# Two transposing groups moved ahead of the first down product in a pipelined transformer block

## The chip, the cores and the metric

One core of a Trainium2 chip. The metric is device time in microseconds of one execution, the median of several runs; lower is better.

## The reference

16 sequences of 512 tokens, width 512, 16 heads of 32. Shortened:

```python
x = x + attention(layernorm(x), Wqkv, bqkv, Wo, bo)     # masked softmax, 16 heads
y = layernorm(x)                                        # all 8192 tokens
scores = sigmoid(y @ router_w.T)                        # 32 experts, top 4 of 3 groups
out = sum over 4 chosen experts: w * (silu(y @ W_gate[e]) * (y @ W_up[e])) @ W_down[e]
shared = silu(y @ shared_gate.T) * (y @ shared_up.T) @ shared_down.T
x = x + out + shared
```

## The kernel before

A first stage goes over the 16 sequences in 18 turns, a second runs the experts. A turn has 126 slots, and every engine walks through the same slots and does in each what is listed for it. In turn i, TensorE works on the score products of sequence i-1 (scores, scores_T), on the projections of sequence i, and on out product, router and shared feed-forward of sequence i-2. These last ones, with the transposes of the normed input of sequence i+1 (xT), are the dense work; `GROUPS` gives its order as (kind, number, slots). It goes through three PSUM banks in turn, so a group waits until the one three places before it has been read. Turns 0 and 2 to 15 use `GROUPS`. A product is split in three: hi x hi, lo x hi, hi x lo, so ScalarE writes a hi half (xT_hi, hT_hi) and VectorE the lo half (xT_lo, hT_lo). A down product takes hT piece by piece, and the last piece is made in the slot behind the last up product. ScalarE's exponentials of scores_T lie in odd slots up to 109, and the transposes of the denominators (L628) in slot 111 wait for all of them.

Of the kernel before, what the change touches and what calls it, by code (L numbers as in the profile page):

```python
# [61 lines left out]
          + [("v", 0, 4)] + [g for t in range(1, TT) for g in (("v", t, 4), ("x2T", t - 1, 1))]  # L62
          + [("x2T", TT - 1, 1), ("router", 0, 4)]
          + [(w, j, 4) for j in range(IB) for w in ("gate", "up")]
          + [("down", 0, 4), ("xT", 0, 1), ("xT", 1, 1), ("down", 1, 4), ("xT", 2, 1), ("xT", 3, 1)]
          + [("down", t, 4) for t in range(2, TT)])

GROUPS_1 = ([g for m in range(HG) for w in ("q", "k") for g in ((w, m, 4), ("none", 0, 4))]
# [1604 lines left out]
```

How the kernel before makes its waits and increments, by code:

```python
def need(eng, sem, count):  # L218
    if not isinstance(count, int) or count > 0:
        eng.wait_ge(sem, count)
# [18 lines left out]
        @block.gpsimd  # L240
        def _(pool):
            pool.memset(c["ident"][:, :], 0.0)
            pool.memset(c["maskrow"][:, :], 0.0)
            pool.memset(c["before"][:, :], 1.0)
            pool.memset(c["zeros"][:, :, :], 0.0).then_inc(zeroed, 1)
            pool.wait_ge(zeroed, 1)
            pool.affine_select(out=c["ident"][:, :], in_=c["ident"][:, :], compare_op=ALU.not_equal, fill=1.0,
                               base=0, pattern=[[-1, P]], channel_multiplier=1)
            tri = c["maskrow"][:, SEQ - P:SEQ]
# [17 lines left out]
        @block.vector  # L267
        def _(dve):
            dve.wait_ge(made, 1)
            dve.tensor_copy(c["tok"][:, :], c["tok_i"][:, :])
            dve.tensor_copy(c["eoff"][:, :], c["eoff_i"])
            empty = c["zeros"][0:E, 0:2, :].rearrange("e a n -> e (a n)")[:, 0:2 * CAPP].rearrange("e (s w) -> e s w", w=2)
            dve.tensor_copy(empty[:, :, 0], c["fill_i"].rearrange("e c p -> e (c p)"))
# [87 lines left out]
        def done_wait(eng, kind, m, s):  # L361
            eng.wait_ge(done[kind], number(kind, m, s))
# [1 line left out]
        def bank_wait(eng, kind, m, s):  # L364
            if kind == "out":
                eng.wait_ge(x1_ready, s * TT + m + 1)
            elif kind == "xT":
                eng.wait_ge(xT_ready, s * TT + m + 1)
            elif kind in ("q", "k"):
                eng.wait_ge(qk_read, number(kind, m, s) * 2)
            elif kind == "v":
```

## Time and profile before

| | |
|---|---|
| time, median of 3 runs | 2357.84 us (2354.3 to 2362.52) |
| profiled execution, its time / its span | 2342.3 us / 2340.6 us |
| TensorE matmul busy | 2171.2 us (93%) |
| ScalarE busy | 1636.1 us (70%) |
| VectorE busy | 1508.6 us (64%) |
| GpSimd busy | 1032.8 us (44%) |
| granted TensorE clock, mean | 0.978 |

Busy time of pipelined matmuls overlaps idle time only roughly: a stream of 128x512 matmuls starts one every 0.22 us, while each is shown as 0.38 us long. So what counts in the timeline is the distance from start to start, and the bracket with an idle time and its releaser. PE is TensorE, PEld its weight loads, ACT ScalarE, DVE VectorE.

### The profile page before, as it was taken

The page shows a single profiled execution, that of the slowest core. Times are in us where ns is not written, and L with a number is a line of the kernel's source. Part 1 is how long each engine was busy: PE and PEld are TensorE (multiplying, and loading weights), DVE is VectorE, ACT ScalarE, POOL GpSimd, SP SyncE. Part 2 cuts the span into 40 slices and gives each one's busy share as a digit, 9 for nine tenths or more (in the row PEclk, how much of TensorE's full clock was granted, in tenths as well). Part 3 has the DMA queues.
Part 4 walks back from the last instruction along what each step waited for, and adds up shares of the span by engine and source line. Part 5 has one row for each costly group of instructions (what it writes and reads, how often), then busy time and mean ns, then how long its engine had stood idle before and what let it go on. Part 6 is the DMA issues. An engine that isn't in the chain of part 4 may idle for free. (4 is left out here: it accounts for less than half of the span.)

```text
span 2340.6 us, 42190 instructions
## 1 busy us (share of the span) xinstructions
PE 2171.2 (93%) x13932; PEld 1139.9 (49%) x13932; DVE 1508.6 (64%) x5014; ACT 1636.1 (70%) x4025; POOL 1032.8 (44%) x1495
## 2 busy tenths in 40 slices
PE   7578999999999999999999999999998887999997
PEld 3234444444444444444444444444444444666664
DVE  4645666666767676666666667676667664767664
ACT  5688686867777878786868777777777524666664
POOL 3233134434344343434344343434342635777785
PEclk9799999999999999999999999999999997999999
DMA  7022222222222222222222222222212125999996
GB/s 235 16 53 61 56 74 58 72 58 78 62 71 65 68 71 63 75 68 65 64 64 64 64 64 64 64 64 64 64 46 82 29 99 166 248 247 248 244 249 130
DMA packets 158362, 222.40 MB, mean 95 GB/s; under 512 B 37824, under 2 KB 91168, under 8 KB 158144
## 3 DMA queue, kind: packets, MB, share of 16 engines
q1 hardware_dynamic: 129472, 177.58, 25.2%
q0 software_dynamic: 28672, 42.12, 8.8%
q8 instruction: 111, 1.82, 0.3%
q14 instruction: 107, 0.88, 0.1%
HBM read 112.65 MB, written 56.46 MB: 72 GB/s over the span
## 5 line engine op out<-in xcount | busy, mean ns | idle before, releaser
L745 ACT ACTIVATE junk<-junk,nmax 128x512 f32<-128x512 f32 (+3 forms) x1024 | 574.1, 570 | 160.1 <-DVE nmax L1046 157.9
L1046 DVE CUSTOM_DVE_ANT_0 junk<-scores,maskrow 128x512 f32<-128x512 f32 (+3 forms) x1024 | 464.9, 486 | 214.0 <-PE scores L591 185.8
L735 ACT ACTIVATE probs<-scores_T 128x512 f32<-128x512 f32 x640 | 376.4, 605 | 45.4 <-PE scores_T L608 45.3
L1211 POOL TENSOR_SCALAR_AFFINE_SELECT probs<-probs 128x256 f32<-128x256 f32 x512 | 194.5, 416 | 340.0 <-ACT probs L735 339.6
L1219 POOL DMA_INDIRECT slots_dram<-rec,idx x256 | 262.8, 1026 | 116.3 <-issue 80.7
L591 PE MATMUL scores<-stack_k,stack_q 96*128 96x512 f16 (+3 forms) x1024 | 249.0, 304 | 47.5 <-DVE nmax L1046 47.4
L608 PE MATMUL scores_T<-stack_q,stack_k 97*128 97x512 f16 (+3 forms) x1024 | 246.9, 303 | 31.4 <-ACT probs L735 27.5
L1204 POOL TENSOR_TENSOR split_q<-glu,split_q 128x512 f16<-128x512 f32 x64 | 76.9, 1202 | 390.6 <-ACT split_q L685 390.6
L745 ACT ACTIVATION_READ_ACCUMULATOR junk<-junk,nmax 128x1 f32 x1024 | 212.5, 207 | 0.0
L213 PE MATMUL dense<-xT_hi,wqkv_hi 128*128 128x512 f16 x512 | 197.0, 385 | 1.5 <-DVE xT_lo L1017 1.5
L214 PE MATMUL dense<-xT_lo,wqkv_hi 128*128 128x512 f16 x512 | 196.2, 383 | 0.0
L215 PE MATMUL dense<-xT_hi,wqkv_lo 128*128 128x512 f16 x512 | 195.8, 382 | 0.0
L608 PEld LDWEIGHTS scores_T<-stack_q,stack_k 97*128 97x128 f16 x1024 | 92.9, 98 | 168.2 <-ACT probs L735 75.6
L591 PEld LDWEIGHTS scores<-stack_k,stack_q 96*128 96x128 f16 x1024 | 97.1, 99 | 158.9 <-DVE nmax L1046 69.7
L1314 POOL DMA_INDIRECT out<-ex_y,ex_sidx x96 | 153.2, 1596 | 43.6 <-issue 25.6
L1017 DVE SCALAR_TENSOR_TENSOR xT_lo<-dense,xT_hi 128x512 f16<-128x512 f32 x128 | 87.8, 690 | 114.2 <-ACT xT_hi L674 114.2
L1294 POOL DMA_INDIRECT ex_xg<-x2n_dram,ex_gidx x96 | 129.0, 1344 | 72.8 <-PE scores L1339 36.2
L617 PE MATMUL o_ps<-probs,v 128*32 128x512 f32 (+3 forms) x2048 | 151.1, 435 | 1.2 <-POOL probs L1211 0.9
L1186 POOL TENSOR_SCALAR mv<-mv 128x1 f32<-128x1 f32 x128 | 29.8, 233 | 234.6 <-DVE mv L830 233.1
L685 ACT ACTIVATE glu<-dense,bqk 128x512 f32<-128x512 f32 x128 | 89.6, 700 | 55.4 <-PE dense L215 53.5
L703 ACT ACTIVATE glu<-dense 128x512 f32<-128x512 f32 x64 | 38.7, 604 | 109.7 <-PE dense L215 109.7
L213 PE MATMUL dense<-sdT_hi,hT_hi 128*128 128x512 f16 x256 | 97.5, 381 | 17.8 <-DVE hT_lo L1038 17.6
(284 smaller groups left out, 5451.3 us busy)
## 6 DMA issues: line engine op xcount, KB each, us to landing
stack_q<-split_q SPq DMA_DIRECT2D x384, 64.0 KB, 2.0
stack_k<-split_k SPq DMA_DIRECT2D x384, 64.0 KB, 2.1
out<-xres SPq DMA_DIRECT2D x67, 256.0 KB, 3.1
x2n<-in_x SPq DMA_DIRECT2D x64, 256.0 KB, 3.7
xres<-in_x SPq DMA_DIRECT2D x64, 256.0 KB, 3.0
x2n_dram<-x2n SPq DMA_DIRECT2D x16, 1024.0 KB, 4.3
stack_q<-in_W_gate SPq DMA_DIRECT2D x16, 512.0 KB, 3.7
stack_q<-in_W_up SPq DMA_DIRECT2D x16, 512.0 KB, 5.3
```

The source lines that it names most:

```text
L213: pe.matmul(out, w[0], x[0], start=start, stop=False)
L214: pe.matmul(out, w[0], x[1], start=False, stop=False)
L215: return pe.matmul(out, w[1], x[0], start=False, stop=stop)
L591: last = pe.matmul(bank[:, at:at + cols], c["stack_q"][0:SROWS, hg, h, qt * P:(qt + 1) * P], c["stack_k"][0:SROWS, hg, h, 0:cols], start=T ...
L608: last = pe.matmul(bank[:, at:at + cols], c["stack_k"][0:SROWS + 1, hg, h, kt * P:(kt + 1) * P], c["stack_q"][0:SROWS + 1, hg, h, kt * P:k ...
L617: last = pe.matmul(bank[h * HD:(h + 1) * HD, kt * P:SEQ], loaded(kt, h), c["probs"][:, h, PCOL[kt]:PCOL[kt] + n], start=kt == 0, stop=kt = ...
L735: act.activation(to, at, ACT.Exp, scale=SCALE / (QS * QS)).then_inc(exp_done, 1)
L745: last = act.activation(x, x, ACT.Exp, scale=-1.0, bias=c["nmax"][:, hg % 2, m:m + 1], accum_out=c["sums"][:, hg % 2, m:m + 1])
L1046: last = dve.tensor_tensor_reduce(out=c["junk"][:, JUNK_AT[f], at:at + cols], in0=ps["scores"][f % 2][:, at:at + cols], in1=c["maskrow"][: ...
L1211: last = pool.affine_select(out=blk, in_=blk, compare_op=ALU.is_ge, fill=0.0, base=0, pattern=[[0, 2], [1, P]], channel_multiplier=-1)
L1219: pool.indirect_dma_start(out=a["slots"], out_offset=bass.IndirectOffsetOnAxis(ap=c["idx"][:, t, k:k + 1], axis=0), in_=c["rec"][:, t, k, ...
L1314: pool.indirect_dma_start(out=to, out_offset=bass.IndirectOffsetOnAxis(ap=e_["sidx"][q][:, ch:ch + 1], axis=0), in_=of, in_offset=None, co ...
```

## The change

Only the order of the dense groups behind the last up product changes. The slots of everything else stay, those of the exponentials, the denominators and the step that makes the last piece of hT (slot 105) too.

```diff
           + [(w, j, 4) for j in range(IB) for w in ("gate", "up")]
-          + [("down", 0, 4), ("xT", 0, 1), ("xT", 1, 1), ("down", 1, 4), ("xT", 2, 1), ("xT", 3, 1)]
+          + [("xT", 0, 1), ("xT", 1, 1), ("down", 0, 4), ("xT", 2, 1), ("down", 1, 4), ("xT", 3, 1)]
           + [("down", t, 4) for t in range(2, TT)])
```

| slots | 105 | 106 | 107 | 108 | 109 | 110 | 111 | 112 to 114 | 115 | 116 |
|---|---|---|---|---|---|---|---|---|---|---|
| before | down 0 | down 0 | down 0 | down 0 | xT 0 | xT 1 | down 1 | down 1 | xT 2 | xT 3 |
| after | xT 0 | xT 1 | down 0 | down 0 | down 0 | down 0 | xT 2 | down 1 | down 1 | xT 3 |

## Rows read from the trace of the kernel before

**Rows 1.** Timeline of TensorE, 1076.5 to 1091.5 us: start, length, instruction, idle before.

```profile
1081.82 0.39 PE L213 MATMUL dense<-sdT_hi,hT_hi 128*128 128x512 f16 x1 [0.69 <-DVE hT_lo L1038]
...
1083.53 0.39 PE L213 MATMUL dense<-sdT_hi,hT_hi 128*128 128x512 f16 x1 [0.66 <-DVE hT_lo L1038]
...
1085.54 0.63 PE L628 MATMUL scores_T<-ident,att 128*128 128x128 f32 x4
```

**Rows 2.** Timeline of ScalarE, the same stretch.

```profile
1082.12 0.63 ACT L719 ACTIVATE hT_hi<-glu 128x512 f16<-128x512 f32 x1
...
1084.32 1.07 ACT L735 ACTIVATE probs<-scores_T 128x512 f32<-128x512 f32 x2
1085.28 0.60 ACT L674 ACTIVATE xT_hi<-dense 128x512 f16<-128x512 f32 x1
...
1086.46 0.60 ACT L674 ACTIVATE xT_hi<-dense 128x512 f16<-128x512 f32 x1
...
1088.50 0.40 ACT L745 ACTIVATE junk<-junk,nmax 128x128 f32<-128x128 f32 x1 [0.95 <-DVE nmax L1046]
```

## The prediction, made before the result was known

> Behind the last up product TensorE is held by ScalarE, which is some 3 us late there and works without a pause until about 1087.5 us. In the sequence shown TensorE loses time twice, 0.69 and 0.66 us, because the low half of h (hT_lo), made from ScalarE's hT_hi, isn't there for pieces 2 and 3 of the first down product [rows 1]. The old order lets the transposed denominators start at 1085.54 [rows 1], just behind the end of the last exponentials at 1084.32 + 1.07 = 1085.39 [rows 2].
>
> The change puts two transposing groups ahead of the first down product. That gives h_lo more time, so both waits, 1.35 us a sequence, should largely go. But nothing is removed: ScalarE's two copies of those groups (starts at 1085.28 and 1086.46, 0.60 us each and about 0.5 apart when back to back) move from behind the last exponentials to ahead of them [rows 2]. TensorE needs all exponentials before it transposes the denominators, and these stay in their slot. By my order of ScalarE's queue the exponentials end at about 1085.4 + 1.0 = 1086.4, the denominators start at 1086.5 in place of 1085.54, and TensorE has no work to fill that time, since everything ahead of them is the same in both orders. So the wait is not lost but moved, and grows by about 1 us a sequence. ScalarE soon idles (0.95 us before 1088.50 [rows 2]), so nothing is given back later. Fourteen turns use this list with down products: 14 x 0.95 = 13 us, less a few where ScalarE is less late; I take 10.
>
> The strongest way to the other side: if ScalarE is less late in most turns than in this one, the exponentials still end in time, the 1.35 us are saved and the kernel takes 2357.84 - 14 x 1.35 = about 2339 us.
>
> I predict 2368 us, range 2350 to 2376; chances: faster by over 0.3% 0.17, within 0.3% 0.27, slower by over 0.3% 0.56.

## The result: 12 us slower

The new order takes 2371.28 us (median of 6 runs, 2369.2 to 2372.83). The kernel before took 2359.9 us over its 6 runs (2354.3 to 2362.52). The ratio is 1.0051, 95% interval 1.0041 to 1.0061, so +12 us, or 10 to 14.

The page of the profile after. The first line is the span, then busy time by engine, then one group of part 5 (busy time, mean ns of one, idle time before it and its releaser).

```profile
span 2369.6 us, 42190 instructions
PE 2178.4 (92%) x13932; PEld 1141.6 (48%) x13932; DVE 1507.9 (64%) x5014; ACT 1638.2 (69%) x4025; POOL 1039.5 (44%) x1495
...
L608 PE MATMUL scores_T<-stack_q,stack_k 97*128 97x512 f16 (+3 forms) x1024 | 247.8, 304 | 46.0 <-ACT probs L735 38.4
```

The page before, the same group and the one of the down products:

```profile
L608 PE MATMUL scores_T<-stack_q,stack_k 97*128 97x512 f16 (+3 forms) x1024 | 246.9, 303 | 31.4 <-ACT probs L735 27.5
...
L213 PE MATMUL dense<-sdT_hi,hT_hi 128*128 128x512 f16 x256 | 97.5, 381 | 17.8 <-DVE hT_lo L1038 17.6
```

The work is the same: 13932 matmuls and 4025 ScalarE instructions, and almost the same busy time. What grew is waiting. Ahead of the scores_T matmuls TensorE now waits 38.4 us for ScalarE's exponentials (probs); it was 27.5 us. The trace after shows no wait of a matmul for hT_lo, where the page before had 17.6 us. Sums over a whole execution are rough, as the profiled execution before was an unusually short one (see the end), so the timeline of one turn comes next.

The same stretch of one turn (turn 9) in the timeline of TensorE after the change. It answers to [rows 1]; columns are start, length, instruction, idle before.

```profile
1087.38 0.39 PE L608 MATMUL scores_T<-stack_q,stack_k 97*128 97x512 f16 x1
...
1089.54 0.39 PE L608 MATMUL scores_T<-stack_q,stack_k 97*128 97x384 f16 x2 [0.47 <-ACT probs L735]
...
1090.44 0.38 PE L213 MATMUL dense<-sdT_hi,hT_hi 128*128 128x512 f16 x1
...
1091.95 0.39 PE L608 MATMUL scores_T<-stack_q,stack_k 97*128 97x256 f16 x2 [0.71 <-ACT probs L735]
1092.18 0.38 PE L213 MATMUL dense<-sdT_hi,hT_hi 128*128 128x512 f16 x1
...
1092.83 0.38 PE L213 MATMUL dense<-sdT_hi,hT_hi 128*128 128x512 f16 x1
...
1093.76 0.39 PE L213 MATMUL dense<-sdT_hi,hT_hi 128*128 128x512 f16 x1
...
1094.20 0.38 PE L215 MATMUL dense<-sdT_hi,hT_lo 128*128 128x512 f16 x1
1096.17 0.63 PE L628 MATMUL scores_T<-ident,att 128*128 128x128 f32 x4 [1.59 <-ACT probs L735]
```

The same stretch before, beside [rows 1]:

```profile
1077.71 0.39 PE L608 MATMUL scores_T<-stack_q,stack_k 97*128 97x512 f16 x1
...
1079.87 0.39 PE L608 MATMUL scores_T<-stack_q,stack_k 97*128 97x384 f16 x2 [0.26 <-ACT probs L735]
...
1082.48 0.38 PE L608 MATMUL scores_T<-stack_q,stack_k 97*128 97x256 f16 x2
...
1084.18 0.60 PE L548 MATMUL dense<-ident,x2n 128*128 128x128 f32 x4
1084.62 0.38 PE L591 MATMUL scores<-stack_k,stack_q 96*128 96x128 f16 x2
1084.84 0.60 PE L548 MATMUL dense<-ident,x2n 128*128 128x128 f32 x4
```

All four pieces of the first down product (the four L213 rows from 1090.44 on) now run without a wait for hT_lo in a bracket. In place of the old waits stand 0.47 and 0.71 us ahead of scores_T, where it was 0.26 us and nothing, and 1.59 us ahead of the transposes of the denominators, each released by an exponential. Between the scores_T matmul at the top of both views and the denominators lies the same work in another order. It took 1085.54 - 1077.71 = 7.83 us and takes 1096.17 - 1087.38 = 8.79 us, 0.96 us more.

ScalarE in the same stretch, answering to [rows 2]:

```profile
1091.79 0.59 ACT L674 ACTIVATE xT_hi<-dense 128x512 f16<-128x512 f32 x1
1092.27 0.63 ACT L719 ACTIVATE hT_hi<-glu 128x512 f16<-128x512 f32 x1
1092.79 0.60 ACT L674 ACTIVATE xT_hi<-dense 128x512 f16<-128x512 f32 x1
1093.27 0.82 ACT L709 ACTIVATE x2n<-x2n,mv 128x512 f32<-128x512 f32 x1
1093.97 0.41 ACT L745 ACTIVATE junk<-junk,nmax 128x128 f32<-128x128 f32 x1
...
1094.95 1.08 ACT L735 ACTIVATE probs<-scores_T 128x512 f32<-128x512 f32 x2
...
1097.28 0.60 ACT L674 ACTIVATE xT_hi<-dense 128x512 f16<-128x512 f32 x1 [0.54 <-PE dense L548]
```

ScalarE has no bracket, so no wait, from the first of these until behind the last exponentials. Both xT_hi copies stand ahead of the last two exponentials; in [rows 2] they stood behind. The step from the hT_hi copy to the start of the last exponentials was 1084.32 - 1082.12 = 2.20 us and is 1094.95 - 1092.27 = 2.68 us: one xT_hi copy inside it. The other is ahead of the hT_hi copy, where it adds 1092.27 - 1091.79 = 0.48 us.

How much is this in one turn? The denominators of the same head group, one turn apart, give the length of a turn. Timeline of TensorE before:

```profile
1085.54 0.63 PE L628 MATMUL scores_T<-ident,att 128*128 128x128 f32 x4
...
1199.79 0.63 PE L628 MATMUL scores_T<-ident,att 128*128 128x128 f32 x4
```

and after, two neighbouring turns earlier in the run:

```profile
865.69 0.63 PE L628 MATMUL scores_T<-ident,att 128*128 128x128 f32 x4 [1.60 <-ACT probs L735]
...
980.93 0.63 PE L628 MATMUL scores_T<-ident,att 128*128 128x128 f32 x4 [1.60 <-ACT probs L735]
```

A turn took 1199.79 - 1085.54 = 114.25 us and takes 980.93 - 865.69 = 115.24 us: +0.99 us. Most steady turns in each trace repeat this to 0.01 us. Only turns 2 to 14 have both the down groups and the transposing groups, and the trace after shows a wait of 1.59 or 1.60 us ahead of the denominators just 13 times, the trace before never. 13 x 0.99 = 12.9 us, in line with the +12 us of the timed runs.

The two profiled executions differ by more, 29 us in span. The one before ran at 2342.3 us, under every one of its timed runs. This is taken up at the end; the result rests on the timed runs.

### The profile page after: what moved, and what is told of

Same layout as the page of the kernel before. It is cut to its first block and busy times, and to the rows that moved or that the text cites. A ratio compares the mean times of both kernels' runs of the same rounds, so it can differ in the third digit from the quotient of the medians.

```text
span 2369.6 us, 42190 instructions
## 1 busy us (share of the span) xinstructions
PE 2178.4 (92%) x13932; PEld 1141.6 (48%) x13932; DVE 1507.9 (64%) x5014; ACT 1638.2 (69%) x4025; POOL 1039.5 (44%) x1495
## 5 line engine op out<-in xcount | busy, mean ns | idle before, releaser
L608 PE MATMUL scores_T<-stack_q,stack_k 97*128 97x512 f16 (+3 forms) x1024 | 247.8, 304 | 46.0 <-ACT probs L735 38.4
L213 PE MATMUL dense<-xT_hi,wqkv_hi 128*128 128x512 f16 x512 | 197.8, 386 | 1.5 <-DVE xT_lo L1017 1.5
L617 PEld LDWEIGHTS o_ps<-probs,v 128*32 128x32 f32 x2048 | 60.4, 109 | 101.7 <-issue 89.6
```

The source lines that it names most:

```text
L213: pe.matmul(out, w[0], x[0], start=start, stop=False)
L608: last = pe.matmul(bank[:, at:at + cols], c["stack_k"][0:SROWS + 1, hg, h, kt * P:(kt + 1) * P], c["stack_q"][0:SROWS + 1, hg, h, kt * P:k ...
L617: last = pe.matmul(bank[h * HD:(h + 1) * HD, kt * P:SEQ], loaded(kt, h), c["probs"][:, h, PCOL[kt]:PCOL[kt] + n], start=kt == 0, stop=kt = ...
```

## The experiments

The theory: TensorE's wait for hT_lo was never the limit. ScalarE, late and in a fixed order, is; its last exponentials set when the denominators start, and the change puts two copies ahead of them. The rivals: TensorE's own new order costs the time (a PSUM bank not yet read, a transposing group that comes too early), or ScalarE's total work bounds the turn.

### Two more ScalarE copies in the old order, ahead of the last exponentials

```diff
--- before
+++ e1_extra_ahead
+                    if attn and fin and i < BATCH and slot == 106:
+                        for n in range(2):
+                            act.activation(c["denT"].bitcast(F16)[:, n * SEQ:(n + 1) * SEQ], c["maskrow"][:, :], ACT.Copy, scale=1.0)
                     if nxt and slot in LN1_SLOT:
                         norm1(i + 1, LN1_SLOT[slot])
```

> The old order of TensorE, but ScalarE does two more copies of 512 columns (about 0.5 us each, into a tensor that nobody reads then) in slot 106 of turns 2 to 15, ahead of the last exponentials. If the loss comes from ScalarE work ahead of the last exponentials alone, this shows it without any new order: the transposes of the denominators in slot 111 start 1.0 us later in each of 14 turns, about 2360 + 14 = 2374 us. If the loss comes from TensorE's new order (bank waits, first down product late), nothing happens: 2360 us.

Measured: 2372.47 us against 2359.5 us for the kernel before (25 runs, shared by this and the next three), ratio 1.0062 (1.0041 to 1.0083), about +15 us (13 us between the medians). The timeline of ScalarE, then that of TensorE:

```profile
975.84 0.63 ACT L719 ACTIVATE hT_hi<-glu 128x512 f16<-128x512 f32 x1
976.36 1.15 ACT L774 ACTIVATE denT<-maskrow 128x512 f16<-128x512 bf16 x2
977.40 0.82 ACT L709 ACTIVATE x2n<-x2n,mv 128x512 f32<-128x512 f32 x1
...
979.09 1.07 ACT L735 ACTIVATE probs<-scores_T 128x512 f32<-128x512 f32 x2
```

```profile
975.54 0.39 PE L213 MATMUL dense<-sdT_hi,hT_hi 128*128 128x512 f16 x1 [0.69 <-DVE hT_lo L1041]
...
977.25 0.39 PE L213 MATMUL dense<-sdT_hi,hT_hi 128*128 128x512 f16 x1 [0.66 <-DVE hT_lo L1041]
...
980.30 0.63 PE L628 MATMUL scores_T<-ident,att 128*128 128x128 f32 x4 [1.13 <-ACT probs L735]
```

The order of TensorE is the old one and both waits for hT_lo are there as before, 0.69 and 0.66 us. Only the wait ahead of the denominators is new, 1.13 us, and the steady turn is 115.32 us long, +1.07; over the 14 turns that have the copies this is 15.0 us. The two copies take 977.40 - 976.36 = 1.04 us of the queue. So ScalarE work in that place, without any change of order, makes a loss of the size of the result.

### The same two copies, behind the last exponentials

```diff
--- before
+++ e2_extra_behind
+                    if attn and fin and i < BATCH and slot == 110:
+                        for n in range(2):
+                            act.activation(c["denT"].bitcast(F16)[:, n * SEQ:(n + 1) * SEQ], c["maskrow"][:, :], ACT.Copy, scale=1.0)
                     if nxt and slot in LN1_SLOT:
```

> The same two additional ScalarE copies in the old order, but in slot 110, behind the last exponentials. ScalarE idles there, so if place is what counts the time stays at 2360 us, within 3 us. If ScalarE's total work counts (it bounds the turn as a whole), it loses as much as with the copies ahead, about 2374 us.

Measured: 2358.42 us, ratio 1.0001 (0.9989 to 1.0013): nothing. ScalarE and TensorE in their timelines:

```profile
973.83 1.06 ACT L735 ACTIVATE probs<-scores_T 128x512 f32<-128x512 f32 x2
...
976.44 1.16 ACT L774 ACTIVATE denT<-maskrow 128x512 f16<-128x512 bf16 x2
977.48 0.60 ACT L754 ACTIVATE att<-scores_T 128x512 f32<-128x512 f32 x1
```

```profile
975.04 0.63 PE L628 MATMUL scores_T<-ident,att 128*128 128x128 f32 x4
```

The extra work is the same, but the exponentials no longer stand behind it, the denominators have no wait, and the turn is 114.25 us as before. ScalarE's total work doesn't bound the turn; work ahead of the last exponentials does.

### The new order, with one norm of ScalarE moved behind the last exponentials

```diff
--- after
+++ e3_norm_late
-LN1_SLOT = {slot + 10 - t: t for slot, t in STAT_SLOT.items()}
+LN1_SLOT = {slot + 10 - t + 4 * (t == TT - 1): t for slot, t in STAT_SLOT.items()}
```

> The new order, with ScalarE's norm of the fourth block of the next input (about 0.7 us of ScalarE) moved from slot 106 to slot 110, behind the last exponentials. By the theory of ScalarE's queue the wait before the denominators shrinks by 0.7 us in each of 14 turns: 2371.3 - 10 = 2361.5 us. If TensorE's own order or its banks make the loss, it stays at 2371 us.

Measured: 2363.23 us, ratio 1.0018 (1.0007 to 1.0029), against 2371.28 for the new order: about 8 us come back. Expected were 10 by a count of 14 turns; the norm exists in 13 of them, and 13 x 0.70 = 9.1 us. TensorE:

```profile
974.32 0.63 PE L628 MATMUL scores_T<-ident,att 128*128 128x128 f32 x4 [0.90 <-ACT probs L735]
```

The wait ahead of the denominators falls from 1.60 to 0.90 us, by just the 0.70 us that the norm holds the queue (1093.97 - 1093.27 in the timeline of ScalarE after), and the steady turn from 115.24 to 114.54 us. TensorE's order is the changed one in full, so that order by itself makes at most 0.29 us of the 0.99. These remaining 114.54 - 114.25 = 0.29 us are what ScalarE's queue alone would leave too, the copies' 0.99 less the norm's 0.70.

### One transposing group ahead instead of two

```diff
--- after
+++ e4_one_group
-          + [("xT", 0, 1), ("xT", 1, 1), ("down", 0, 4), ("xT", 2, 1), ("down", 1, 4), ("xT", 3, 1)]
+          + [("xT", 0, 1), ("down", 0, 4), ("xT", 1, 1), ("down", 1, 4), ("xT", 2, 1), ("xT", 3, 1)]
```

> Only the first transposing group goes ahead of the first down product (xT 0 in slot 105, down 0 in 106 to 109, xT 1 in 110, the rest as in the old order). One ScalarE copy in place of two comes ahead of the last exponentials: half of the delay, 0.5 us a turn, 2360 + 7 = 2367 us. If the saved waits for hT_lo count as much as the delay, one group is enough to save most of them and the time is at or under that of before, 2352 to 2360 us.

Measured: 2363.42 us, ratio 1.0022 (1.0011 to 1.0034), +5 us (3 to 8). The steady turn is 114.75 us long, +0.50: half the loss for one copy in place of two. ScalarE's and TensorE's timelines:

```profile
968.45 0.59 ACT L674 ACTIVATE xT_hi<-dense 128x512 f16<-128x512 f32 x1
968.93 0.63 ACT L719 ACTIVATE hT_hi<-glu 128x512 f16<-128x512 f32 x1
...
971.13 1.07 ACT L735 ACTIVATE probs<-scores_T 128x512 f32<-128x512 f32 x2
```

```profile
972.35 0.63 PE L628 MATMUL scores_T<-ident,att 128*128 128x128 f32 x4 [0.45 <-ACT probs L735]
```

The time is 3.6 us under the expected 2367 us, of which 0.5 us are the fourteenth turn that doesn't have the copy. The other expectation, that the saved wait for hT_lo pays, fails: TensorE's idle time before the down matmuls on hT_lo falls from 17.6 to 10.2 us over the run, and the kernel is still slower, by the time of one copy.

## Why the prediction was right, but for two smaller steps

The main cause of the 12 us is shown. The reordering puts two ScalarE copies (xT_hi, the hi half of the transposed input, 0.60 us long each, of which 0.48 us hold the queue) ahead of ScalarE's last exponentials of the turn, and TensorE can't transpose the denominators before these are done. TensorE's wait there was at most 0.26 us in a steady turn and is 1.60 us. Two dummy copies of nearly the same length, put in that place of the old kernel without touching TensorE's order, lengthened a turn from 114.25 to 115.32 us (2372.5 us in all); the same two copies behind the last exponentials left it at 114.25 us (2358.4 us against 2359.5). The changed kernel has 115.24 us.

- **That the first down product's waits would go.** It held. TensorE waited 0.69 and 0.66 us a turn for the low half of h, which VectorE makes from ScalarE's copy, and the changed kernel shows no wait for it there.
- **That this gains nothing.** It held. In the old kernel TensorE came to the denominators 0.26 us before they could start (its last transposes start at 1084.84 us and take 0.44, the denominators start at 1085.54), although it had waited 1.35 us shortly before. Both waits had the same source, a ScalarE that worked without a pause. Taking one of them away only makes TensorE arrive earlier at the next.
- **That the turn grows by the time of the two copies, about 0.95 us.** It grows by 0.99 us. With only one of the two groups moved ahead it grew by 0.50 us (2363.4 us in all). The dummy copies also show the order of the queue: the exponentials stood behind them, though nobody waits for the copies. The Trainium skill ("PSUM — Partial Sum Buffer", section "Engine vs sequencer instructions") says that ScalarE's queue is strictly first in, first out; the trace agrees, as 1.04 us of copies that nobody waits for delay the exponentials when they stand ahead of them. It also says ("ScalarE: Activation LUTs", section "What ACT_TABLE_LOAD costs") that an activation with immediate scale and bias takes 186 ns + 0.833 ns an element, with some 93 ns of overlap back to back. An estimate from that page for 512 elements is 0.61 us, 0.52 us back to back; the trace has 0.60 and 0.48 us, which is near.
- **That nothing is given back later in the turn.** It held. ScalarE had 0.95 us of idle time a little behind the denominators and waits again for TensorE's transposes afterwards, so it loses its lateness either way; what TensorE loses at the denominators stays lost.
- **The count of turns.** This step missed a little: fourteen turns were counted, but the last sequence has no next one to transpose, so the copies exist with the down products in thirteen. 13 x 0.99 = 12.9 us. The forecast had 14 x 0.95 = 13 us, so by luck the turn too many made up for a turn's price that was 0.04 us too low. It then lowered this to 10 because ScalarE might be less late in some turns. That discount had no ground: the wait of 1.6 us stands in all thirteen. The forecast was 2368 us, the kernel takes 2371.3; 2.1 us of the miss come from the base, 2357.84 us in the first three runs and 2359.9 in all six.
- **Where the saved wait goes.** The forecast put it all at the denominators. This step missed: a part lands earlier, as ahead of the scores_T matmuls TensorE now waits 0.47 and 0.71 us where it waited 0.26 and nothing. The sum is what was said: from the scores_T matmul ahead of all these waits to the denominators the same work took 7.83 us and takes 8.79, +0.96, near the 0.99 us that the turn grew.
- **The way to the other side.** The forecast's rival case was a ScalarE less late in most turns than in the one shown, with a gain of 1.35 us a turn, 2339 us. It doesn't occur: the long wait ahead of the denominators stands in all thirteen turns, and even with 0.70 us of other ScalarE work, one norm, moved behind the last exponentials, the reordered kernel still takes 2363.2 us. In it the wait ahead of the denominators is 0.90 us and no down piece waits for the low half of h.

## What to carry to other kernels

A wait in a trace can be worth nothing to remove, as here, where the engine that releases it is itself late and busy without a pause: follow that engine's queue to the next thing that TensorE needs from it, here the last exponentials before the denominators. When a group of matmuls is moved earlier, its copy out of PSUM moves earlier in another engine's fixed order too, and is paid by whatever stands behind it there. Two copies of 0.5 us in the wrong place cost 13 turns x 0.99 us, and two dummy ones cost nothing in a place where that engine was soon to idle. A cheap test for it is to add the same work to the old kernel in both places.

## What was not expected of the hardware

One profiled execution can mislead about the total. The one of the kernel before took 2342.3 us, while 25 timed runs of that kernel lay between 2354.52 and 2363.46 us. The kernel with two extra copies behind the exponentials, whose steady turns are as long (114.25 us), had a span of 2359.7 us. Part of the difference of the two lies behind the steady turns. Three stretches with the same 730 matmuls, the last of the first stage, in the windows view of the kernel before, of the one with the two extra copies behind, and of the changed one (start:end, length, busy time by engine and instructions, granted clock, DMA share, GB/s):

```profile
1795.00:1938.00 143.00, 114.67 (x730) 56.34 (x728) 89.79 (x329) 62.17 (x149) 65.54 (x94) 0.91 0.18 60
```

```profile
1800.00:1956.00 156.00, 119.62 (x730) 58.06 (x728) 89.35 (x329) 62.09 (x149) 65.73 (x94) 0.89 0.16 55
```

```profile
1812.00:1967.00 155.00, 120.86 (x730) 58.20 (x728) 89.17 (x329) 62.14 (x150) 66.32 (x94) 0.88 0.16 55
```

The same work takes 143 us there and 155 to 156 us in the other two, at a mean granted clock of 0.91 against 0.89 and 0.88, so at the lower of its two levels (1.2 of 2.4 GHz) for part of the time. What lets this stretch run 12 us shorter in one execution isn't settled by these runs; the busy time of TensorE accounts for only 5 to 6 us of it. The 29 us between the spans of the two traces are then these 12 us, 12.9 us of the change, and some 4 us that lie elsewhere and weren't followed up, while the timed medians differ by 11 to 12. So the length of a steady turn, which repeats to 0.01 us, was the better measure.
